# Local attention in a chain of twelve layers: projections and norms one group earlier, masks as 32x64 products, last groups in banks of their own

**Trace summary.** The page is one execution under the profiler, slowest core; times in us unless marked ns, Lnnn a source line. Parts: engine busy times, 40 slices in busy tenths (PEclk is TensorE's granted clock), DMA queues, the critical chain, the costliest instruction groups (busy, mean ns, idle before and its releaser), DMA issues.

```text
span 2003.0 us, 36848 instructions
## 1 busy us (share of the span) xinstructions
PE 1685.2 (84%) x13664; PEld 884.9 (44%) x13664; DVE 1299.4 (65%) x2611; ACT 1153.5 (58%) x2711; POOL 579.3 (29%) x727
## 2 busy tenths in 40 slices
PE   6897889798898889889688884978999877899986
PEld 2555345543455435553244332324555352355535
DVE  4875577545776577744577277637788464788856
ACT  3665455544455546555356664564888735488872
POOL 2552145301554045410265103313232001333200
PEclk9999999999899999989879897996999988699997
DMA  4000000000000000000252000015544000544401
GB/s 183 17 18 7 1 17 17 12 1 1 17 12 17 1 11 18 17 1 0 46 105 52 1 1 0 0 25 101 101 94 85 17 28 16 109 97 91 94 3 63
DMA packets 55016, 75.01 MB, mean 37 GB/s; under 512 B 5748, under 2 KB 38740, under 8 KB 54328
## 3 DMA queue, kind: packets, MB, share of 16 engines
q1 hardware_dynamic: 54840, 72.66, 16.0%
HBM read 46.39 MB, written 16.88 MB: 32 GB/s over the span
## 4 chain that ended last, share of the span: by engine, by line
PE 62%; DVE 13%; ACT 11%; issue 7%; POOL 4%; DMA 2%; SPq 0%; DVEq 0%; POOLq 0%; ACTq 0%
PE ps L195 58%; ACT arena L631 4%; DVE arena L1484 3%; PE ps L521 2%; ACT arena L1455 2%; DVE arena L702 2%; DVE arena L746 2%; ACT arena L268 1%; ACT arena L270 1%; PE ps L616 1%; PE ps L1365 1%; DVE arena L1493 1%; DMA arena<-arena 1%; DVE arena L721 1%; DMA arena<-scratch 1%
## 5 line engine op out<-in xcount | busy, mean ns | idle before, releaser
L195 PE MATMUL ps<-arena 32*64 32x128 f32 (+10 forms) x10152 | 705.0, 316 | 88.7 <-ACT arena L1455 25.5
L195 PEld LDWEIGHTS ps<-arena 32*64 32x64 f32 (+6 forms) x10152 | 397.7, 127 | 390.3 <-issue 124.5
L1455 ACT ACTIVATE arena<-ps 128x512 f32<-128x512 f32 (+1 forms) x640 | 333.8, 576 | 79.2 <-PE ps L195 70.4
L1484 DVE TENSOR_REDUCE arena<-ps 128x2 f32<-128x512 f32 x512 | 322.6, 685 | 87.2 <-PE ps L195 85.3
L195 PE MATMUL ps<-arena,w_L0f 128*128 128x512 f32 (+3 forms) x800 | 328.2, 542 | 16.9 <-DVEq L2488 9.3
L631 ACT ACTIVATE arena<-ps,arena 128x128 f32<-128x128 f32 x512 | 226.2, 460 | 136.0 <-DVE arena L748 136.0
L195 PE MATMUL ps<-arena,const 128*128 128x512 f32 (+1 forms) x536 | 186.1, 653 | 70.9 <-DVE arena L1966 22.1
L195 PEld LDWEIGHTS ps<-arena,w_L0f 128*128 128x128 f32 (+2 forms) x800 | 142.0, 192 | 142.4 <-issue 102.8
L828 POOL TENSOR_TENSOR arena<-arena 128x512 f32<-128x512 f32 x128 | 133.0, 1045 | 244.4 <-DVE arena L726 244.4
L702 DVE TENSOR_TENSOR arena<-ps,arena 128x1024 f32<-128x1024 f32 x128 | 152.4, 1205 | 10.0 <-PE ps L195 7.3
L642 ACT ACTIVATE arena<-ps 128x512 f32<-128x512 f32 x128 | 76.8, 600 | 94.4 <-DVE arena L702 91.7
(11 more groups left out here) (227 smaller groups left out, 2134.2 us busy)
## 6 DMA issues: line engine op xcount, KB each, us to landing
scratch<-arena SPq DMA_DIRECT2D x40, 384.0 KB, 2.8
arena<-scratch SPq DMA_DIRECT2D x80, 192.0 KB
arena<-scratch SPq DMA_DIRECT2D x80, 128.0 KB
arena<-arena SPq DMA_DIRECT2D x64, 128.0 KB, 2.3
arena<-scratch SPq DMA_DIRECT2D x80, 88.0 KB
arena<-in_experts SPq DMA_DIRECT2D x16, 256.0 KB, 4.4
w_L0f<-in_L0f SPq DMA_DIRECT2D x2, 1557.0 KB, 12.2
arena<-arena SPq DMA_DIRECT2D x80, 12.0 KB
```

The costliest lines, as they stand in the source:

```text
L195: return self.nc.tensor.matmul(o, lhsT, rhs, start=start, stop=stop, skip_group_check=True)
L1455: S.activation(self.pt[g % 4][:, e, 0:both], ps[:, self.shifted_bank(2 * g + e), 0:both], ACT.Exp, scale=self.scale).then_inc(self.exped.s ...
L1484: o = V.tensor_reduce(mx, ps[:, self.score_bank(s), :].rearrange("p (t s) -> p t s", t=2), AXX, ALU.max)
```

**Timings so far.**

| | before |
|---|---|
| median of 3 runs | 2002.47 us (1995.29 to 2004.57) |
| span of the profiled execution | 2003.0 us |
| TensorE matmul busy | 1685.2 us, 84%, 13664 matmuls |
| VectorE busy | 1299.4 us, 65% |
| ScalarE busy | 1153.5 us, 58% |
| GpSimd busy | 579.3 us, 29% |
| L631, exponentials of the local attention, 512 | 226.2 us |
| L746, maxima of the scores, 64 | 78.3 us, 1223 ns each |
| L702, rotations, 128 | 152.4 us, 1205 ns each |
| L521, turns, 512 | 79.1 us |

**Task.**

```python
def _layer(x, wqkv, qs, ksc, wo, lg, lb, w1, b1, w2, b2):
    h = shift_token(x)
    q, k, v = jnp.split(h @ wqkv, 3, axis=-1)          # 8 heads of 64
    q, k, v = (to_heads(q), to_heads(k), to_heads(v))
    q = l2norm(q) * qs
    k = l2norm(k) * ksc
    q, k = rotary_xpos(q, k)
    o = local_attention(q, k, v)      # windows of 64 queries, own and former window of keys
    x = x + o.transpose(0, 2, 1, 3).reshape(b, n, INNER) @ wo
    h = shift_token(x)
    ...                               # layer norm, then a gated MLP (the glu stage)

# in local_attention
    sim = jnp.einsum('bhwid,bhwjd->bhwij', bq, bk)
    mask = (i < j) | (i > j + WINDOW) | (j == -1)
    sim = jnp.where(mask, -jnp.finfo(sim.dtype).max, sim)
    out = jnp.einsum('bhwij,bhwjd->bhwid', jax.nn.softmax(sim, axis=-1), bv)
```

**Change tried.**

- The pairs of projections run 6 groups ahead instead of 5, the loop starts at -6; the norm sums of a chunk come one step earlier (G % 4 == 2), and the keys of its two sequences are normed in the two steps after.
- The mask of a group: 4 matmuls of 128x128 by 256 columns become 16 of 32x64, two for each of 4 heads and 2 windows of queries, placed ahead of the waits for the placed and normed keys. The scores of the first 128 queries are also made in windows of 64.
- Groups from 13 on (`late`) put two heads in one bank, so that odd and even groups use different pairs of banks 0 to 3. Turns from group 9 on go partly, from 12 on wholly, through banks 4 and 5; sums over heads of the last three sequences through bank 7; the weighing of the last groups comes a step later. The shifts and the norm of the glu stage are placed anew around them.
- The masks are cast by GpSimd instead of VectorE, and TensorE waits for that only before the first score; the unused tables `meanrow`, `tilerow` and `mask_k` go.

```diff
@@ -362,7 +364,7 @@
 
 
 
-    GROUPS, BLOCKS, TILES = 2 * BATCH, 8, 4
+    GROUPS, BLOCKS, TILES, OUT_AWAY, LATE, PAIRED, LAST = 2 * BATCH, 8, 4, 5, 10, 13, 13
     glu = None
 
     def __init__(self, k, l):
@@ -425,7 +428,7 @@
         return n % 4 if n < self.BLOCKS else 4 + (n // 2 + 1 + n % 2) % 2
 
     def value_bank(self, v):
-        return 4 + v % 2
+        return 4 + (v + 1) % 2
 
     def prod_at(self, n):
 
@@ -458,15 +461,15 @@
             self.read(eng, n - 3)
         else:
             self.read(eng, n - (2 if second else 0))
-            self.wait_ge(eng, self.v_copied, z - 1 if second else z - 2)
+            self.wait_ge(eng, self.v_copied, z - 2 if second else z - 3)
         k.mm(k.ps[:, self.block_bank(n), :], k.wp(self.w, "qkv")[:, i * P:(i + 1) * P], self.H[c % 2]).then_inc(self.projected.sem, 1)
 
     def value(self, eng, v):
 
         k = self.k
         c, at = v // self.TILES, v % self.TILES * P
-        if v > 2:
-            self.read(eng, 2 * (v + 1) + 1)
+        if v > 1:
+            self.read(eng, 2 * v + 5)
         self.wait_ge(eng, self.v_copied, v - 1)
         k.mm(k.ps[:, self.value_bank(v), :], self.H[c % 2][:, at:at + P], k.wp(self.w, "qkv")[:, 2 * INNER:3 * INNER]).then_inc(self.valued.sem, 1)
 
@@ -481,50 +484,99 @@
         o.then_inc(self.norm_summed.sem, 1)
 
     def score(self, eng, G):
-        k, ps, mm = self.k, self.k.ps, self.k.mm
+        k, mm = self.k, self.k.mm
         b, g, at = G // 2, G % 2, G // 2 % PER * SEQ
         y = self.y[b // PER % 2]
-        self.wait_ge(eng, self.placed, self.BLOCKS * (b // PER) + 4)
-        self.wait_ge(eng, self.normed, G + 1)
-        self.wait_ge(eng, self.exped, 2 * G)
-        for j in range(4):
-            mm(ps[:, j, 0:SEQ], k.ident_b[:], k.local, stop=False)
-        for half in range(2):
-            for j in range(4):
-                rows = slice(32 * j, 32 * j + 32)
-                mm(ps[:, j, 0:P], y[rows, 2 * g + half, at:at + P], y[rows, 4 + 2 * g + half, at:at + P], start=False, stop=half == 1)
-        for half in range(2):
-            for w in range(2):
-                q0 = at + P + w * WINDOW
-                for j in range(4):
-                    rows = slice(32 * j, 32 * j + 32)
-                    o = mm(ps[w * WINDOW:(w + 1) * WINDOW, j, P:SEQ], y[rows, 2 * g + half, q0:q0 + WINDOW], self.keys(y[rows, 4 + 2 * g + half, at:at + SEQ], w),
-                           start=False, stop=half == 1)
+        if G < 2:
+            self.wait_ge(eng, self.normed, G + 1)
+        if self.r == 0 and G == 0:
+            eng.wait_ge(k.ready, 1)
+        self.wait_ge(eng, self.exped, 2 * (G - 1 if self.late(G) and self.late(G - 1) else G))
+        for js in ((0, 1), (2, 3)) if self.late(G) else ((0, 1, 2, 3),):
+            if js == (2, 3):
+                o.then_inc(self.half_scored.sem, 1)
+                self.wait_ge(eng, self.half_scored, G - self.PAIRED + 1)
+            for x in range(2):
+                for w in range(2):
+                    for j in js:
+                        rows = slice(32 * j, 32 * j + 32)
+                        mm(self.scores(G, j)[w * WINDOW:(w + 1) * WINDOW], k.shifted[x][rows], k.local[x][rows, 3 * WINDOW * w:3 * WINDOW * w + SEQ], start=x == 0, stop=False)
+            self.wait_ge(eng, self.placed, self.BLOCKS * (b // PER) + 4)
+            self.wait_ge(eng, self.normed, G + 1)
+            for t in range(2):
+                for half in range(2):
+                    for w in range(2):
+                        q0 = at + t * P + w * WINDOW
+                        for j in js:
+                            rows = slice(32 * j, 32 * j + 32)
+                            kb = y[rows, 4 + 2 * g + half, at:at + SEQ]
+                            o = mm(self.scores(G, j)[w * WINDOW:(w + 1) * WINDOW, t * P:(t + 1) * P], y[rows, 2 * g + half, q0:q0 + WINDOW],
+                                   self.keys(kb, w) if t else kb[:, 0:P], start=False, stop=half == 1)
         o.then_inc(self.scored.sem, 1)
+
+    def late(self, G):
+
+        return G >= self.PAIRED
+
+    def scores(self, G, j):
+
+        if self.late(G):
+            return self.k.ps[:, 2 * (G % 2) + j % 2, j // 2 * SEQ:(j // 2 + 1) * SEQ]
+        return self.k.ps[:, j, 0:SEQ]
+
+    def all_scores(self, G):
+
+        ps = self.k.ps
+        if self.late(G):
+            return ps[:, 2 * (G % 2):2 * (G % 2) + 2, :].rearrange("p x (y t s) -> p y x t s", y=2, t=2)
+        return ps[:, 0:4, 0:SEQ].rearrange("p (y x) (t s) -> p y x t s", y=2, t=2)
 
     def keys(self, y, w):
 
         parts = y.rearrange("p (x s) -> p x s", s=WINDOW)
         return parts[:, 2:4] if w else parts[:, 2:0:-1]
 
+    def turn_bank(self, q):
+
+        G = q // 2 + 1
+        if G >= self.LAST:
+            return 4 + (G + q) % 2
+        return 4 + (G + 1) % 2 if q % 2 and G >= self.LATE else 6
+
+    def weighed_at(self, G):
+
+        if G < self.LAST:
+            return G - 1 if self.live(G - 1) else None
+        return G - 2 if self.LAST <= G - 1 and self.live(G - 2) else None
+
+    def out_bank(self, b):
+
+        return 7 if b >= self.OUT_AWAY else 6
+
     def turn(self, eng, q):
 
         k, G, p = self.k, q // 2, q % 2
         self.wait_ge(eng, self.scaled, q + 1)
-        if p:
+        bank = self.turn_bank(q)
+        if bank != 6:
+            self.read(eng, self.BLOCKS * NCHUNK)
+            self.wait_ge(eng, self.v_copied, min(G + 4, self.TILES * NCHUNK))
+            self.wait_ge(eng, self.turn_copied, q - 1)
+        elif p:
             self.wait_ge(eng, self.turn_copied, q)
         else:
             self.wait_ge(eng, self.o_copied, G)
-        self.wait_ge(eng, self.added, (G - 1) // 2)
+            self.wait_ge(eng, self.added, min((G - 1) // 2, self.OUT_AWAY))
         for j in range(2):
             for t in range(2):
-                o = k.nc.tensor.transpose(k.ps[:, 6, (2 * j + t) * P:(2 * j + t + 1) * P], self.prob[G % 2][:, 2 * p + j, t, :], k.K("ident"))
+                o = k.nc.tensor.transpose(k.ps[:, bank, (2 * j + t) * P:(2 * j + t + 1) * P], self.prob[G % 2][:, 2 * p + j, t, :], k.K("ident"))
         o.then_inc(self.turned.sem, 1)
 
     def weigh(self, eng, G):
         k, mm = self.k, self.k.mm
         b, g = G // 2, G % 2
         self.wait_ge(eng, self.turn_copied, 2 * G + 2)
+        self.wait_ge(eng, self.o_copied, G)
         self.wait_ge(eng, self.mixed, 32 * (b + 1))
         va = self.va[b % 3]
         for p in range(2):
@@ -537,9 +589,13 @@
 
     def sum_heads(self, eng, b):
         k = self.k
-        self.wait_ge(eng, self.o_copied, min(2 * b + 3, self.GROUPS))
+        self.wait_ge(eng, self.o_copied, 2 * b + 2 if b >= self.OUT_AWAY else 2 * b + 3)
+        if b == self.OUT_AWAY:
+            self.wait_ge(eng, self.normed, self.GROUPS)
+        elif b > self.OUT_AWAY:
+            self.wait_ge(eng, self.added, b)
         for j in range(4):
-            o = k.mm(k.ps[:, 6, 0:SEQ], k.wp(self.w, "wo")[:, j * P:(j + 1) * P], self.oT[b % 2][:, j, :], start=j == 0, stop=j == 3)
+            o = k.mm(k.ps[:, self.out_bank(b), 0:SEQ], k.wp(self.w, "wo")[:, j * P:(j + 1) * P], self.oT[b % 2][:, j, :], start=j == 0, stop=j == 3)
         o.then_inc(self.summed.sem, 1)
 
     def tensor(self, eng, ch):
@@ -550,17 +606,18 @@
             c = self.normed_at(G)
             if self.live(G):
                 self.score(eng, G)
-            if self.keyed_at(G) is not None:
-                self.spread_norms(eng, self.keyed_at(G), 1)
-            if G == self.GROUPS:
-                self.center(eng, 1)
+            for x in range(2):
+                if self.keyed_at(G, x) is not None:
+                    self.spread_norms(eng, self.keyed_at(G, x), x)
+            if G >= self.LAST and self.weighed_at(G) is not None:
+                self.weigh(eng, self.weighed_at(G))
             if self.batch_at(G) is not None:
                 self.sum_heads(eng, self.batch_at(G))
             if G == self.GROUPS:
                 self.glu.norm.mean(eng, 0)
-            if G == -1:
-                for v in range(2):
-                    self.value(eng, v)
+                self.center(eng, 1)
+            if G == -2:
+                self.value(eng, 0)
             if c is not None:
                 self.norm_sums(eng, c)
             if self.value_at(G) is not None:
@@ -574,26 +631,25 @@
                 self.turn(eng, 2 * G - 2)
             if self.pair_at(G) is not None:
                 self.project(eng, G, 0)
-            if G == self.GROUPS:
-                self.center(eng, 2)
             if self.live(G - 1):
                 self.turn(eng, 2 * G - 1)
             if self.pair_at(G) is not None:
                 self.project(eng, G, 1)
             if G == self.GROUPS:
                 self.glu.norm.mean(eng, 1)
-            if self.live(G - 1):
-                self.weigh(eng, G - 1)
-            if c is not None:
-                self.spread_norms(eng, c, 0)
```

(111 more changed lines are left out.)

25 lines of the change are left out of this document (12 added, 13 removed).

**Estimate beforehand.** A serial loop of exponentials, scores and maxima was taken to bound four attention stages. 2 + 5.4 + 5 - 1.5 = 10.9 us a stage, 44 us in four, plus 1 us: 2002 - 45 = 1957 us; predicted 1958, range 1938 to 1982 us.

**Outcome.** Change in run time: -2.8%.

The changed kernel takes 1947.33 us (median of 4 runs, 1946.15 to 1947.62), the kernel before 2000.11 us (median of 4, 1995.29 to 2004.57; the table ahead has the first three of them): a ratio of 0.9724, 95% interval 0.970 to 0.9749. It is faster by 53 us.

The account below looks back on a forecast made before the run.

Parts of the forecast that it names:

- the form of the scores: Score path of the local attention groups: new masks and key products save 0.15 us a group, about 2 us a stage.
- the chunk borders: Three borders a stage, as between groups 3 and 4: norms one group ahead save 1.8 us each, 5.4 us.
- the last groups: Groups 14 and 15, scored during earlier exponentials in own banks: about 3 us each, less 1 us for later turning and weighing.
- near even: Key products of the first 128 queries: twice as many at half the width, so about no change in cost.
- the longer start: Ahead of group 0 in each stage: one more pair of projections costs about 1.5 us.
- start of the program: TensorE no longer waits for the cast masks: about 1 us saved, once.
- The way to a slower kernel: Small mask products cost more, say 0.9 us a group, and earlier projections cancel the border gain: 2015 us; chance slower 0.03.

**Why the prediction was right in its direction and size, and where its terms missed.**

The forecast was 1958 us within 1938 to 1982 us; 1947 us was measured. It named the right mechanism: in each of the four stages of local attention a serial loop sets the pace, from the exponentials of one group over scores and maxima to the exponentials of the next. But the term for the form of the scores was far too small, those for the chunk borders and the last groups were too large, and the clock had none. That the sum came out within 11 us is luck, as these errors cancelled. (Its terms add up to 1957 us, with 0.15 us in 16 groups taken as 2 instead of 2.4 us.)

Some words for what follows. An interval is the time from the first exponential of one group to that of the next; the loop of a stage is the sum of its 15 intervals; a gap is the time from the last group of a stage to the first of the next.

**The main cause is the form of the scores: sixteen mask products of 32x64 instead of four of 128x128, and divided products for the first 128 queries.** With the old form put back alone the changed kernel took 1973.0 us instead of 1947.3 us, 25.7 us of the 53; with the new form alone the kernel before took 1968.6 us instead of 1999.9 us, 31.2 us (18 to 42 us by the interval of the ratio, and with a share of the clock in it). Either way it is the largest share. This was the step that failed most: the prediction gave it 8 us in all. It had sized the masks at 0.35 to 0.45 us against 0.60 us by their busy time, 2 us a stage, and put the divided products at nothing, as "near even". With the masks left new and only the products undivided, the loop of the first stage was 3.9 us longer than in the changed kernel; with both in the old form it was 5.8 us longer. So the masks are worth 1.9 us a stage, near the forecast, and the divided products, the term at nothing, 3.9 us. That split rests on the first stage alone, for in the others the kernel with undivided products ran its last groups at a low clock.

What counts is when the maxima can begin. From the first mask product to the maxima it took 1.99 us before and 1.42 us after: the key products now start 0.22 us after the first mask instead of 0.53 us, and the divided products end 0.26 us sooner. The sixteen mask products show 0.42 us together, where four products of the same 256 columns show 0.60 us, so that small products on different rows and columns of the array run side by side. The Trainium skill, "TensorE: Matmul & The Clock Gate", section "Part 3: Packing small matmuls — row/col tiling", says that tiles at different positions of the array work concurrently; the trace agrees with it.

**Not all of the form's gain is on the loop.** 0.57 us in 64 groups would be 36 us. In a plain group of the kernel before the interval is 7.60 us, and with the new form alone it is 7.59 us: the small product that negates the maxima reads two operands in SBUF and waits until GpSimd's instruction ends, so it grew from 0.55 to 1.10 us. With the maxima in PSUM all 52 such rows took 0.17 us, which shows the cause. It was not the only limit: one interval fell from 7.59 to 6.66 us, but the next grew from 8.14 to 9.26 us, as VectorE then waited 1.42 us for turned probabilities, and the loop was only 0.3 us shorter.

**At full clock the parts can be told apart.** These are loops of one stage at a granted clock of 1.00: of the kernel before, of that kernel with the new form alone, of the kernel with the new form and the new banks and places of the last groups but the norms and projections as before, and of the changed kernel (columns: length, busy time of PE, PEld, DVE, ACT and POOL, granted clock, DMA share, GB/s).

```profile
51.68:183.13 131.45, 113.77 (x1434) 70.23 (x1432) 96.36 (x164) 79.24 (x289) 62.28 (x58) 1.00 0.07 16
```

```profile
251.54:378.15 126.61, 107.61 (x1854) 68.24 (x1852) 97.39 (x164) 79.24 (x289) 62.27 (x58) 1.00 0.07 17
```

```profile
46.55:169.34 122.79, 109.65 (x1850) 70.63 (x1848) 95.89 (x163) 78.61 (x289) 62.12 (x58) 1.00 0.08 17
```

```profile
50.06:167.69 117.63, 105.51 (x1843) 69.55 (x1842) 92.29 (x161) 77.53 (x287) 60.82 (x57) 1.00 0.08 18
```

The steps are 4.8, 3.8 and 5.2 us a stage. But the gap between the third stage and the fourth was 75.28, 75.26, 78.73 and 81.18 us in these four kernels (granted clock 0.98, 0.98, 0.96 and 0.98): the form gives nothing back there, the rearranged last groups 3.5 us and the earlier norms and projections 2.5 us. That leaves the form as the largest net gain.

**A part of the 53 us is TensorE's clock, which the prediction had no term for.** Before the change the loops of the second to fourth stage were 2.2, 1.7 and 5.7 us longer than the first one, after it at most 0.4 us: 8.9 us. In the fourth stage of before the granted clock was 0.80 and 0.69 in the two stretches of 10 us where the last groups ran, and their two last intervals were 8.61 and 11.0 us instead of 7.22 and 8.34 us. The first gap of before took 79.70 us at 0.92, its third, with as many matmuls, 75.28 us at 0.98: 4.4 us. Behind the fourth stage, in code that did not change, 5.0 us were won at 0.91 instead of 0.90. Together this is an estimate of some 18 us of the 57.4 us between the two profiled spans, if all of the last term is the clock. The profiled execution of before was the slowest of its four, 4.5 us above their median, so for the medians some 14 us are left. Twenty runs of the kernel before lay between 1992.5 us at a mean clock of 0.937 and 2016.3 us at 0.923; a line through them falls 1.5 us for each 0.001, and from 0.932 to the changed kernel's 0.940 that is some 12 us. The line is fitted to one kernel; that it holds between two is not shown, as the clock is itself a result of how the work lies. What makes the clock fall was not found.

**Norms one group ahead: the mechanism was right, the size somewhat too large.** The prediction took 5.4 us a stage for the three borders between chunks less 1.5 us for the longer start, 3.9 us. With norms and projections put back the kernel took 1958.2 us, 10.9 us more, 2.7 us a stage. The border gained nearly what was said (10.08 to 7.17 us), and 1.8 us came back in the group that now takes the norm sums (7.59 to 9.42 us), near the 1.4 us of the forecast; the start of a stage cost 2.4 to 3.5 us instead of 1.5 us. That the masks now stand ahead of the waits for placed and normed keys adds little: with the new form but norms as before a border took 10.23 us with the masks behind these waits and 10.08 us with them ahead.

**Last groups in banks of their own: well below what was said.** The prediction had 5 us a stage, 20 us. The intervals before groups 14 and 15 fell to 5.2 us, as forecast. But group 13, now scored in two halves, takes 1.3 us more, and with the scores of the last groups in shared banks again the kernel took 1960.1 us, 12.7 us more, 3.2 us a stage. The whole rearrangement is worth less. Going from the new form alone (1968.6 us) to the new form with all of the new banks and turns but not the earlier norms (1958.2 us) gave 10.4 us, and 3.1 us of it are the earlier start of the program (TensorE began at 9.00 instead of 12.11 us), which leaves 7.3 us, 1.8 us a stage: what the later weighing, turning and summing leave to do comes after the loop, in the 3.5 us of the gap.

Sum by terms, forecast against measured: form 8 against 26 us (31 us with a share of the clock in it), borders 16 against 11 us, last groups 20 against 7 to 13 us, start of the program 1 against 2.7 us (TensorE's first product at 8.95 instead of 11.62 us), clock nothing against some 14 us, which is no term of its own beside the others but lies in part within them. The way to a slower kernel, small mask products that cost 0.9 us a group more, did not come about at all: they cost less than the large ones. Its 2015 us doesn't follow from its terms either: 0.9 us in 64 groups are 58 us, and with no gain at the borders the forecast's other terms leave 15 us, which gives 2045 us.

**What to carry to other kernels.**

Price a change of many small matmuls by the stretch from its first instruction to the first one that waits for it, not by busy time: products on different 32-row and 64-column parts of the array overlap, and here 16 of them let the next begin after 0.22 us where 4 large ones took 0.53 us. Price each part of such a change by itself; here the part called even was the larger one, 3.9 us a stage against 1.9 us. When an interval does not move though its longest path got shorter, look for a small row that grew; here a product of 8 elements went from 0.55 to 1.10 us behind GpSimd. Count the prologue of work done one step ahead in every stage (2.4 to 3.5 us here), and the work that a shorter loop leaves behind its end, and compare stretches at the same granted clock before a difference is put down to the code: the new form alone took 31.2 us off, of which only 4.8 us a stage, 19 us, show in loops at full clock.

**What the runs showed of the hardware.**

- A VectorE product of 128x8 with both operands in SBUF took 0.17 us with GpSimd idle and up to 1.19 us with it busy; with one of them in PSUM it was at most 0.168 us in all 52 groups.
- One change of 8 products a group (undivided instead of divided) came with a granted clock of 0.63 over the 20 us of the second stage's last groups, where the changed kernel has 0.97 (357 to 367 us), and with a time longer by 50 us, of which 3.9 us a stage show at full clock. So a kernel near such a fall can lose far more than its added work. The changed kernel's four runs lay within 1.5 us, the ten of this one within 28 us.
